# A transformer block on one core: the pace of the maxima, the loads of the experts' weights, and the order of the slots' scaling

**Trace summary.** How to read it: one execution, slowest core, us unless ns; L and a number is a source line. 1 busy time by engine, 2 the same in 40 slices (tenths; PEclk the granted TensorE clock), 3 DMA queues, 4 the chain that set the end, 5 groups by cost and what they waited for, 6 DMA issues and landing times.

```text
span 3386.6 us, 45423 instructions
## 1 busy us (share of the span) xinstructions
PE 3117.8 (92%) x17679; PEld 1562.6 (46%) x17679; DVE 2247.6 (66%) x4403; ACT 1760.0 (52%) x3199; POOL 329.7 (10%) x193
## 2 busy tenths in 40 slices
PE   5799999998889999998989999999997999999999
PEld 2433334447553333453854333344575433334467
DVE  4878787562677788746367778866536877884632
ACT  2356666564236666645414666654541566664560
POOL 3200000210400000111130000012122000001200
PEclk9799999999999999999999999999999999999999
DMA  4322201015412220002542202000453220100042
GB/s 132 90 39 39 39 2 38 13 50 186 150 26 33 39 39 26 20 7 98 173 122 51 35 5 39 27 20 7 136 169 100 39 39 11 30 26 26 14 156 92
DMA packets 123555, 201.89 MB, mean 60 GB/s; under 512 B 10094, under 2 KB 106996, under 8 KB 120232
## 3 DMA queue, kind: packets, MB, share of 16 engines
q1 hardware_dynamic: 110820, 148.58, 13.6%
q10 hardware_dynamic: 12520, 50.40, 8.0%
HBM read 156.01 MB, written 42.16 MB: 59 GB/s over the span
## 4 chain that ended last, share of the span: by engine, by line
PE 74%; DVE 15%; DMA 3%; ACT 3%; issue 2%; POOL 1%; SPq 1%; ACTq 0%; DVEq 0%; POOLq 0%
PE ps L682 15%; PE ps L662 10%; DVE pm L1251 10%; PE ps L602 9%; PE ps L837 7%; PE ps L783 7%; PE ps L615 6%; PE ps L853 3%; PE ps L863 2%; DMA R<-in_L_ffn_w_dram 2%; PE ps L562 2%; PE ps L726 2%; ACT R L965 2%; PE ps L647 2%; PE ps L666 1%
## 5 line engine op out<-in xcount | busy, mean ns | idle before, releaser
L1251 DVE TENSOR_REDUCE pm<-ps 128x1 f32<-128x512 f32 (+4 forms) x2560 | 1371.7, 601 | 292.1 <-PE ps L602 204.7
L965 ACT ACTIVATE R<-ps 128x512 f32<-128x512 f32 (+1 forms) x2240 | 1170.9, 595 | 673.8 <-PE ps L662 466.0
L662 PE MATMUL ps<-R 99*128 99x512 bf16 (+3 forms) x2560 | 830.4, 354 | 20.6 <-DMA R<-nrow 8.1
L602 PE MATMUL ps<-R 96*128 96x512 bf16 x1536 | 578.7, 386 | 41.4 <-DVE pm L1251 35.1
L682 PE MATMUL ps<-R 128*17 128x512 f32 (+3 forms) x5120 | 534.3, 536 | 0.0
L602 PEld LDWEIGHTS ps<-R 96*128 96x128 bf16 x1536 | 147.3, 97 | 436.2 <-DVE pm L1251 341.5
L662 PEld LDWEIGHTS ps<-R 99*128 99x128 bf16 x2560 | 241.1, 98 | 187.7 <-ACT R L965 94.9
L682 PEld LDWEIGHTS ps<-R 128*17 128x17 f32 x5120 | 119.1, 97 | 280.0 <-issue 169.5
L837 PE MATMUL ps<-R 128*128 128x512 f32 x512 | 233.3, 614 | 12.7 <-ACT R L1032 12.7
L615 PE MATMUL ps<-R 128*128 128x257 f32 x1024 | 235.9, 386 | 4.1 <-ACT R L916 3.6
L783 PE MATMUL ps<-snT,R 128*128 128x512 f32 x512 | 230.1, 593 | 0.0
(11 more groups left out here) (151 smaller groups left out, 3338.8 us busy)
## 6 DMA issues: line engine op xcount, KB each, us to landing
R<-in_L_ffn_w_dram SPq DMA_DIRECT2D x64, 1024.0 KB, 7.3
R<-q_parts ACTq DMA_DIRECT2D x12, 768.0 KB
R<-k_parts ACTq DMA_DIRECT2D x12, 768.0 KB
R<-in_L_attn_x_dram SPq DMA_DIRECT2D x16, 512.0 KB, 8.3
q_parts<-R SPq DMA_DIRECT2D x16, 512.0 KB, 3.7
k_parts<-R SPq DMA_DIRECT2D x16, 512.0 KB, 3.4
R<-in_L_attn_x_dram SPq DMA_DIRECT2D x4, 2048.0 KB, 8.2
x_park<-R SPq DMA_DIRECT2D x16, 512.0 KB, 2.6
```

Of the source, the lines that this page charges most:

```text
L602: last = mm(ps[:, bank, :], qt(4 * c + r), kt(4 * kc, 4), start=True, stop=True)
L662: last = mm(bank[:, i * w:(i + 1) * w], kst[g % 2][0:BROWS, h0 + i, j * P:(j + 1) * P], qst[g % 2][0:BROWS, h0 + i, (c + 1) * CH - w:(c + ...
L965: A(Eb[s % ESLOTS][:, h0:h0 + n, 0:w], ps[:, u % NST, 0:n * w].rearrange("p (n w) -> p n w", n=n), ACT.Exp, scale=SCALE).then_inc(s_ex, 1)
L1251: mx = lambda o, i: V.tensor_reduce(o, i, AX.X, ALU.max)
```

**Starting point.**

- median of 3 runs: 3385.86 us
- the profiled execution: 3388.39 us, span 3386.6 us
- TensorE busy: 3117.8 us, 92%
- VectorE busy: 2247.6 us, 66%
- ScalarE busy: 1760.0 us, 52%
- chain that ended last: PE 74%, DVE 15%, DMA 3%, ACT 3%
- maximum reductions (L1251): 2560, 601 ns each
- matrix products of the scores (L662): 2560, 354 ns each

**Task.**

```python
# attention, 16 heads of 16, causal
scores = jnp.einsum('bhqd,bhkd->bhqk', q, k) * scale
scores = jnp.where(causal, scores, jnp.finfo(scores.dtype).min)
attn = jax.nn.softmax(scores, axis=-1)
out = jnp.einsum('bhqk,bhkd->bhqd', attn, v)
...
# experts: E=8, S=128 slots each, HID=1024
logits = jnp.einsum('bnd,esd->bnes', xn, sn)
dispatch = jax.nn.softmax(logits, axis=1)
combine = jax.nn.softmax(logits.reshape(b, n, e * s), axis=-1)
slots = jnp.einsum('bnd,bnes->besd', xn, dispatch)
h = jnp.einsum('besd,edh->besh', slots, w1) + b1[None, :, None, :]
h = jax.nn.gelu(h, approximate=False)
eo = jnp.einsum('besh,ehd->besd', h, w2) + b2[None, :, None, :]
out = jnp.einsum('bmd,bnm->bnd', eo.reshape(b, e * s, DIM), combine)
```

**Modification.** Three things change. The pace of the maxima is no longer one straight line with steps where a chunk's need lies above it; it runs along straight pieces through those needs that no other need lies above. The two weight matrices of an expert get a semaphore each: the first is loaded once the hidden products that last read its buffer are done, the second once the output products are. In the last tile of the slots' sum the halves change order, the first half signals by itself, VectorE scales the slots of experts 0 to 3 first, TensorE starts expert 0 after these, and the hidden products of even experts go to banks 6 and 7, those of odd experts to banks 0 and 1.

```diff
 def max_pace():
-    lead, behind = values_by(7), 8
-    end = FIRST_UNIT[FIRST_STEP[NK - 1]] - behind
-    least = {FIRST_UNIT[FIRST_STEP[k]]: min(MU, ROWS_AT[k] + behind) for k in range(NK)}
+    behind = 8
+    goals = [(0, values_by(7))] + [(FIRST_UNIT[FIRST_STEP[k]], min(MU, ROWS_AT[k] + behind)) for k in range(1, NK - 1)]
+    goals.append((FIRST_UNIT[FIRST_STEP[NK - 1]] - behind, MU))
+    corners = [goals[0]]
+    while corners[-1] != goals[-1]:
+        u0, m0 = corners[-1]
+        corners.append(max((x for x in goals if x[0] > u0), key=lambda x: ((x[1] - m0) / (x[0] - u0), x[0])))
     out = []
-    for u in range(SU):
-        out.append(max(out[-1] if out else 0, min(MU, lead + (MU - lead) * u // end), least.get(u, 0)))
-    return out
+    for (u0, m0), (u1, m1) in zip(corners, corners[1:]):
+        out += [m0 + -((m0 - m1) * (u - u0) // (u1 - u0)) for u in range(u0, u1)]
+    return out + [MU] * (SU - len(out))
...
+HIDDEN_BANK = [6, 0]
...
                 for e in range(NR):
                     sp.wait_ge(s_sl, b * 16 + 4 * (e + 1))
-                    load_expert(e)
+                    load_first(e)
+                    load_second(e)
...
                 for e in range(NR, E):
+                    sp.wait_ge(s_h, b * 8 + e - NR + 1)
+                    load_first(e)
                     sp.wait_ge(s_y, b * 8 + e - NR + 1)
-                    load_expert(e)
+                    load_second(e)
...
-                    for k in range(KD):
-                        for mh in range(2):
-                            last = mm(ps[:, 2 * k + mh, :], xn[:, n, k * P:(k + 1) * P], L[:, n, mh * 512:(mh + 1) * 512],
-                                      start=n == 0, stop=n == NT - 1)
+                    for i in range(4):
+
+                        k, mh = (i % 2, i // 2) if n == NT - 1 else (i // 2, i % 2)
+                        last = mm(ps[:, 2 * k + mh, :], xn[:, n, k * P:(k + 1) * P], L[:, n, mh * 512:(mh + 1) * 512],
+                                  start=n == 0, stop=n == NT - 1)
+                        if n == NT - 1 and i == 1:
+                            last.then_inc(s_slh, 1)
                     last.then_inc(s_sl, 1)
...
-                pe.wait_ge(s_sT, b * 4 + 4)
+                pe.wait_ge(s_sT, b * 4 + 2)
 
                 def hidden(e):
-                    pe.wait_ge(s_ew[e % NR], b * 32 * len(range(e % NR, E, NR)) + 32 * (e // NR + 1))
+                    pe.wait_ge(s_ew1[e % NR], b * 16 * len(range(e % NR, E, NR)) + 16 * (e // NR + 1))
+                    if e == 1:
+                        pe.wait_ge(s_sT, b * 4 + 4)
                     if e >= 2:
                         pe.wait_ge(s_g, b * 8 + e - 1)
                     for j in range(JH):
                         for k in range(KD):
-                            last = mm(ps[:, 2 * (e % 2) + j // 4, (j % 4) * P:(j % 4 + 1) * P],
+                            last = mm(ps[:, HIDDEN_BANK[e % 2] + j // 4, (j % 4) * P:(j % 4 + 1) * P],
...
                 def expert_out(e):
+                    pe.wait_ge(s_ew2[e % NR], b * 16 * len(range(e % NR, E, NR)) + 16 * (e // NR + 1))
                     pe.wait_ge(s_g, b * 8 + e + 1)
...
                 dve.wait_ge(s_be, b * 8 + 8)
-                dve.wait_ge(s_sl, b * 16 + 16)
-                for k in range(KD):
-                    for mh in range(2):
+                dve.wait_ge(s_slh, b + 1)
+                for mh in range(2):
+                    if mh:
+                        dve.wait_ge(s_sl, b * 16 + 16)
+                    for k in range(KD):
                         V.scalar_tensor_tensor(out=slotsT[:, k, mh * 512:(mh + 1) * 512], in0=ps[:, 2 * k + mh, :],
```

More of the change, by code:

```diff
@@ L383, in adaln_block @@
         s_sl = sem("dispatch_tile_used")
+        s_slh = sem("first_slots_in_psum")
         s_sT = sem("slots_ready")
-        s_ew = [sem(f"expert_weights_loaded{i}") for i in range(NR)]
+        s_ew1 = [sem(f"first_weights_loaded{i}") for i in range(NR)]
+        s_ew2 = [sem(f"second_weights_loaded{i}") for i in range(NR)]
         s_b2 = sem("b2_loaded")
@@ L486, in _, with load_first, load_second @@
                                  xres[:, 4 * c:4 * c + 4, :].rearrange("p t d -> p (t d)")).then_inc(s_park[c], 16)
-                def load_expert(e):
-                    sp.dma_start(w1s[e % NR], w1[e].rearrange("(k p) h -> p k h", p=P)).then_inc(s_ew[e % NR], 16)
-                    sp.dma_start(w2s[e % NR], w2[e].rearrange("(j p) d -> p j d", p=P)).then_inc(s_ew[e % NR], 16)
+                def load_first(e):
+                    sp.dma_start(w1s[e % NR], w1[e].rearrange("(k p) h -> p k h", p=P)).then_inc(s_ew1[e % NR], 16)
+                def load_second(e):
+                    sp.dma_start(w2s[e % NR], w2[e].rearrange("(j p) d -> p j d", p=P)).then_inc(s_ew2[e % NR], 16)
                 for e in range(NR):
                     sp.wait_ge(s_sl, b * 16 + 4 * (e + 1))
-                    load_expert(e)
+                    load_first(e)
+                    load_second(e)
                 sp.wait_ge(s_sl, b * 16 + 16)
@@ L1058, in _ @@
                     for j in range(JH):
-                        last = A(hTe[e % 2][:, j, :], ps[:, 2 * (e % 2) + j // 4, (j % 4) * P:(j % 4 + 1) * P], ACT.Gelu,
+                        last = A(hTe[e % 2][:, j, :], ps[:, HIDDEN_BANK[e % 2] + j // 4, (j % 4) * P:(j % 4 + 1) * P], ACT.Gelu,
                                  bias=b1T[:, e * JH + j:e * JH + j + 1])
```

**Forecast.** TensorE, busy 92% of the span, was taken as the bound, with only short waits to win. From 3386 us, 28 for maxima, 15 for experts' weights and 4.5 for slots came off: 3338 us, between 3314 and 3364.

**Effect.** Faster: a run takes 2.5% less time than it did.

The changed kernel takes 3299.1 us (median of 4 runs, 3297.0 to 3301.45) against 3382.95 us before (median of 4 runs). The ratio is 0.975, with a 95% interval of 0.9732 to 0.9768: 84 us less.

A forecast was written before the change was run, and what follows sets the result against it.

The forecast's parts named there:

- The maxima: Attention's pace of maxima: even line instead of three steps up per batch, 7 us per batch, 28 us in all.
- the first step up: 12 maxima on TensorE without a score between, before late rows; removing it wins 4 us net per batch.
- the second and third together: Steps of 9 and 6 maxima without a score between, later in each batch; removing both wins 3 us per batch.
- The clock: Behind the first step: granted clock 0.57 in the following 6 us, said to lose another 2.6 us.
- The experts' weights: Hidden products wait 16.4 us for weights; loading the two matrices apart lets the first leave earlier: 15 us back.
- The slots: Wait for scaled slots, 13.8 us over four batches; first expert needs two scalings of four: 4.5 us off.
- The way to slower: Before the first point the steeper line makes VectorE the limit, starving ScalarE and lowering TensorE's clock: 3400 us; slower given 0.05.

**Why the prediction was wrong, point by point.**

The forecast was 3338 us, between 3314 and 3364; the kernel took 3299.1 us. The direction was right, and so were the sizes of two terms; the term of the maxima was about half of what came. The main cause of the gain is the new pace of the maxima: put alone into the kernel before, it took 57.7 us off, to 3324.83 us. The experts' weights apart, alone, took 18.9 us off. The slots' new order with the new banks was not run alone; the 7.3 us that the two leave of the 84 us are its share if the parts add up.

**The maxima, 28 us forecast: this step failed.** The forecast took 4 us net for the first step up, 3 us for the second and third together and nothing for the end of a batch: 7 us per batch. Measured with the new pace alone it is 57.7 us, 14.4 us per batch. Between the traces of before and after, cut where both kernels have made the same number of maxima, it is 16.6 us per batch: 3.7 us for the first step, 4.7 and 4.8 us for the second and third, and 3.4 us for the end. So the first step was priced right, the other two at a third of their 9.5 us, and the end was missing. Three things were misread:

- The steps were priced by their number of units, 12 units at 4 us and then 9 and 6 at 3 us together. What they cost did not shrink with the step. In all three TensorE turned the chunk's rows and then made seven more maximum units with no score between these (at the third step one score unit stood between the rows and the seven): from turning the rows to the chunk's first score it is 5.1, 5.0 and 5.4 us in the first batch. ScalarE, which lives on scores, ran dry meanwhile (at the first step for 10.2 us, at the third for 4.4 us). The first step also had to pay for the new line, which is steeper only ahead of it (1.22 for 1.08 maxima per score unit): at score unit 80 the changed kernel has made 12 maxima more and stands 5.2 us later in two batches, 5.0 and 3.5 us later in the other two, and then needs 2.4 us to the next unit, where the kernel before, with its step of 13, needed 10.8 us.
- Two limits lay on each other. At the first step of the kernel before VectorE's reduces end at 230.27 us, TensorE's products for maxima at 229.32 us, and the rows let the first score start at 229.97 us: TensorE waits only 0.65 us for the rows, and at the third step not at all. The listed waits for rows, 8.1 us, therefore say little of what late rows cost. With the rows late and no step in the line, the kernel took 3348.88 us, and the stretches that held steps were as long as before (365.7 against 365.0 us per batch): to take away the bunch alone gives nothing. The other half, early rows with the bunch kept, was not run as such; with the steps made earlier and so larger, no wait for rows was left and the kernel took 3436.77 us. The straight line, eight maximum units past each chunk's rows, takes both away, and VectorE and ScalarE work side by side: in nine microseconds at the first step (221 to 230 us) ScalarE is busy 5.94 us, where it was 0.00.
- The new line rounds up, and so the last block of maxima of a batch and the rows that depend on it are no longer back to back. TensorE waited 2.0 us there for VectorE's chain of five short operations, with a lower clock behind it in three of four batches. This one number changed in the kernel before, and nothing else, made it 8.6 us faster. The forecast looked at the three large steps and not at the end.

**The clock, 2.6 us of the first step's price: counted too high.** The granted clock was indeed 0.57 on average in the 6 us behind the step, near half, the lower level of 1.2 GHz; ahead of it TensorE had waited for VectorE and for the rows. The Trainium skill says that waits between bursts of products send the clock back to half rate, so that each next burst starts slow, in "TensorE: Matmul & The Clock Gate", section "HAM oscillation — how this bites in real kernels". The trace agrees at the first step, with 0.50 to 0.53 in the seven score units behind it in all four batches; behind the second step the clock fell in three batches of four, and behind the third it stayed at 1.00. With products of zeros in the gaps it stayed at 1.00 everywhere there, and the seven score units behind the first step took 3.1 us for 4.6: 1.5 us, not 2.6. The whole kernel gained 4.4 us, the added products' own time included: behind the step ScalarE's exponentials were soon the limit, and a faster TensorE could only wait for them.

**The experts' weights, 15 us forecast: held, somewhat low.** The weights apart, alone, gave 18.9 us. All of the listed waits went (16.4 us), and no new wait for the second matrix came in their place, although the two matrices of an expert, 2 MB asked for together, took up to 9 us and an expert's products take 7.03 us: the loads start earlier, and three buffers carry them to the last expert.

**The slots, 4.5 us forecast: held, by the traces alone.** The stretch ahead of the first hidden product is 1.3 us shorter in each batch, 5.3 us in all. A part is given back: the first output product now waits for ScalarE (4.5 us over four batches, where before only its weight loads waited, 0.2 us in each batch). In the third batch ScalarE is at the combine exponentials until 2375.00 us and loads a table for 1.28 us before the first Gelu, while TensorE has the hidden products of two experts done by 2376.70 us and starts the first output product at 2378.63 us.

**The way to slower, the steeper line making VectorE the limit: hardly seen.** The waits of the full maxima for VectorE rose from 53 to 85 in number and from 35.1 to 40.7 us, but those of the diagonal blocks fell from 39.8 to 24.3 us. The first 45 score units take 2.8 to 2.9 us longer in three of four batches, with 7 maxima more among them. The clock stays at 1.00 there.

What stays open is how much a step of the old size would cost if its rows came early, and why the gain at equal work is so nearly the same at the second and third step, where only the second waits for its rows.

**What to carry to other kernels.**

A listed wait can be much less than what its cause costs: here a bunch of one engine's work idled ScalarE while it lasted and VectorE afterwards, and the profile shows this not as a wait of TensorE but as a busy time of 0.00 in a stretch. Before pricing a stall, find all limits that end at the same time; taking one away may give nothing, as here with the bunch alone. When two paces of the same work are compared, cut the traces where both have done the same amount. Look at the last items of a schedule as well as at its large jumps, and put a unit of other work between a result and the instruction that reads it.

**What the runs showed of the hardware that was not expected.**

Products of zeros kept TensorE's granted clock at 1.00 where it had been 0.72 and 0.57. Of four small transfers issued by one queue, the first three cost 0.70 us each to issue and the last landed 1.75 us after its issue began, so that 48 rows of 128 bf16 values need 4.3 us from VectorE's copy to the product that reads them. The same stall did not always lower the clock: behind the second step the seven score units took 3.1 us in one batch, at a clock of 1.00, and 3.7 to 4.6 us in the others, at 0.62 to 0.65.
